# Two moves in TensorE's queue of a selective-scan kernel: u * D opens a pair's sum, and two halves of a convolution go ahead of transposes

### What does this kernel compute?

```python
u, z = split(xn @ in_w.T)
u = silu(conv1d(u, conv_w) + conv_b)                 # causal, 4 taps
x_dbl = u @ xproj_w.T                                # gives dt, B, C
dt = softplus(x_dbl[..., :16] @ dt_w.T + dt_b)
h = exp(dt * A) * h + dt * B * u                     # scan over time, 16 states
y = sum_n(h_n * C_n) + u * D                         # u * D is the skip term
out = (y * silu(z)) @ out_w.T
```

### Which lines change?

Three moves in TensorE's queue, with the same instructions: u * D of a pair now runs when the pair opens, behind the wait for y_gated and ahead of the wait for the first weighed state, and its products clear the banks in place of the first transposes. The second half (taps 2 and 3) of the next chunk's block 1 goes ahead of the transposes of loop step 9 instead of behind them, and that of block 3 ahead of those of step 14.

```diff
             def add_skip(c, pair):
...
                         pe.matmul(y_block(t, m2), u_s[slot_of(c)][:, m, t * P:(t + 1) * P], skip[:, d, m, :],
-                                  start=False, stop=False, skip_group_check=True)
+                                  start=(t % 2 == 0 and m2 == 0), stop=False, skip_group_check=True)
 
             def reduce_state(c, i):
...
                 if opens:
                     need(pe, y_gated, PAIRS * c + i // NST)
+                    add_skip(c, i // NST)
                 wait_weighed(pe, n)
...
-                                       is_transpose=True, start=(opens and t % 2 == 0 and m2 == 0),
+                                       is_transpose=True, start=False,
...
             def side(c, i):
...
-                    if i == 9:
-                        project_u(x_, 1, SIDE_B, range(2, 4))
...
-                    if i == 14:
-                        project_u(x_, 3, SIDE_B, range(2, 4))
...
             for c in range(NCH):
                 for i in range(UNITS):
+
+                    if c + 1 < NCH and i == 9:
+                        project_u(c + 1, 1, SIDE_B, range(2, 4))
+                    if c + 1 < NCH and i == 14:
+                        project_u(c + 1, 3, SIDE_B, range(2, 4))
                     if not on_pool(unit(c, i)):
                         reduce_state(c, i)
                     if i >= REDUCE_LAG and on_pool(unit(c, i - REDUCE_LAG)):
                         reduce_state(c, i - REDUCE_LAG)
-                    if i % NST == SKIP_AT:
-                        add_skip(c, i // NST)
                     side(c, i)
```

More of the change, by code:

```diff
@@ L77 @@
 REDUCE_LAG = 2
-SKIP_AT = 5
 TAKE_AT = 1
```

### Where does the old version spend its time?

One profiled execution on the slowest core, in us unless ns is written; L12 is line 12 of the kernel. 1 busy time (PEld: TensorE's weight loads), 2 busy tenths in 40 slices (PEclk: granted clock), 3 DMA queues, 4 the chain that ended last, 5 costly groups with the idle time before them and its releaser, 6 DMA issues.

```text
span 1164.7 us, 13195 instructions
## 1 busy us (share of the span) xinstructions
PE 978.5 (84%) x4436; PEld 659.5 (57%) x4436; DVE 957.7 (82%) x1079; ACT 667.6 (57%) x1111; POOL 897.4 (77%) x419
## 2 busy tenths in 40 slices
PE   7879868986997599779977997799675788989998
PEld 5455546555755465556456555655464566666654
DVE  4878989899989998998989899989899988534231
ACT  3876864576468546765775476558665752323332
POOL 4689899889979998999899989988999866310000
PEclk8879978987998799779978987898788899999999
DMA  8335454444445444344445544443574421000011
GB/s 263 109 109 169 128 165 153 148 147 145 154 136 172 151 162 152 137 154 150 157 146 164 162 147 137 153 163 129 161 253 146 139 67 42 1 0 1 1 37 37
DMA packets 86032, 149.82 MB, mean 129 GB/s; under 512 B 12018, under 2 KB 17992, under 8 KB 85674
## 3 DMA queue, kind: packets, MB, share of 16 engines
q1 hardware_dynamic: 85132, 148.38, 39.3%
q10 hardware_dynamic: 832, 0.60, 0.2%
HBM read 146.33 MB, written 2.62 MB: 128 GB/s over the span
## 4 chain that ended last, share of the span: by engine, by line
PE 52%; DVE 21%; issue 8%; ACT 8%; POOL 6%; DMA 4%; SPq 0%; POOLq 0%; DVEq 0%; ACTq 0%
PE psum L727 17%; PE psum L796 11%; DVE psum L1654 10%; PE psum L1106 5%; PE psum L772 4%; DVE state L1661 4%; DVE state L1654 4%; DMA b_bc<-bc_scratch 3%; PE psum L1037 3%; POOL state L583 3%; PE psum L1013 3%; PE psum L735 2%; POOL state L602 2%; ACT psum L1269 2%; PE psum L829 2%
## 5 line engine op out<-in xcount | busy, mean ns | idle before, releaser
L583 POOL TENSOR_TENSOR state<-dtu,b_bc 128x1024 f32<-128x1024 f32 x255 | 594.7, 2361 | 8.9 <-PE psum L796 8.8
L796 PE MATMUL psum<-ident,state 128*128 128x128 f32 x2048 | 314.6, 312 | 152.0 <-DVE state L1661 120.4
L796 PEld LDWEIGHTS psum<-ident,state 128*128 128x128 f32 x2048 | 276.5, 162 | 244.9 <-DVE state L1661 109.1
L1269 ACT ACTIVATE psum<-dt,a_neg 128x512 f32<-128x512 f32 x512 | 331.9, 682 | 144.0 <-DVE state L1661 113.1
L602 POOL TENSOR_TENSOR state<-state,c_bc 128x1024 f32<-128x1024 f32 x88 | 207.5, 2358 | 50.5 <-issue 27.1
L1654 DVE TENSOR_TENSOR_SCAN psum<-psum,state 128x512 f32<-128x512 f32 x168 | 195.9, 1211 | 25.5 <-ACT psum L1269 20.4
L1654 DVE TENSOR_TENSOR_SCAN psum<-psum,carry,state 128x512 f32<-128x512 f32 x168 | 206.0, 1272 | 9.3 <-ACT psum L1269 8.9
L1661 DVE TENSOR_TENSOR state<-psum,c_bc 128x1024 f32<-128x1024 f32 x168 | 205.6, 1224 | 5.3
L727 PE MATMUL psum<-normT,fold_w 128*128 128x512 f32 x448 | 201.5, 592 | 0.2 <-ACT normT L1206 0.2
L727 PEld LDWEIGHTS psum<-normT,fold_w 128*128 128x128 f32 x448 | 80.5, 190 | 81.5 <-issue 81.5
L1654 DVE TENSOR_TENSOR_SCAN state<-psum,carry,state 128x512 f32<-128x512 f32 x88 | 107.8, 1267 | 5.1 <-ACT psum L1269 5.1
(11 more groups left out here) (153 smaller groups left out, 1064.7 us busy)
## 6 DMA issues: line engine op xcount, KB each, us to landing
b_bc<-bc_scratch SPq DMA_DIRECT2D x256, 256.0 KB, 3.7
c_bc<-bc_scratch SPq DMA_DIRECT2D x256, 256.0 KB, 3.7
w<-in_w SPq DMA_DIRECT2D x2, 1024.0 KB, 7.1
out<-resid SPq DMA_DIRECT2D x8, 256.0 KB, 2.2
conv_bc<-in_f_conv_w SPq DMA_DIRECT2D x1, 1024.0 KB, 9.8
conv_bc<-in_b_conv_w SPq DMA_DIRECT2D x1, 1024.0 KB, 9.3
proj_w<-in_proj_w SPq DMA_DIRECT2D x1, 654.5 KB, 5.7
ids<-in_ids SPq DMA_DIRECT2D x2, 256.0 KB, 6.0
```

Of the source, the lines that this page charges most:

```text
L583: pool.tensor_tensor(state[:, n % RING, :, :], dtu_s[slot_of(c)][:, 2 * pair:2 * pair + 2, :], b_bc[:, r, :].unsqueeze(1).to_broadcast([P, ...
L796: mm = pe.matmul(y_block(t, m2), state[:, n % RING, m2, t * P:(t + 1) * P], ident[:, :], is_transpose=True, start=(opens and t % 2 == 0 an ...
L1269: act.activation(banks[:, m2, :], dt_s[slot_of(c)][:, m, :], ACT.Exp, scale=a_neg[:, d, q, m:m + 1]).then_inc(decay_ready, 1)
```

### What were the times without the change?

| | |
|---|---|
| time, median of 3 | 1163.73 us (1163.71 to 1163.74) |
| profiled execution, its time / its span | 1166.54 us / 1164.7 us |
| TensorE busy | 978.5 us (84%) |
| VectorE busy | 957.7 us (82%) |
| GpSimd busy | 897.4 us (77%) |
| ScalarE busy | 667.6 us (57%) |
| granted TensorE clock, mean | 0.892 |

### Faster or slower?

Change in run time: -1.4%.

The changed kernel took 1149.32 us (median of 4, 1148.19 to 1150.12) against 1163.74 us: a ratio of 0.986, 95% interval 0.9837 to 0.9883, or 14.4 us less. The profiled execution has a span of 1147.1 us against 1164.7 us, 17.6 us less: that of the kernel before took 1166.54 us, 2.8 us above its median.

What follows compares the result with a forecast made beforehand. It took TensorE's backlog from u * D to the gate, with no idle time, as the bound; 1.4 and 1.3 us in seven chunks gave 19 us, less 1 us a chunk given back, leaving 12 us: 1152 us, range 1142 to 1161.

Steps and rivals of the forecast that it cites:

- u * D out of the backlog: TensorE's queue before a pair's gate: u * D, 1.95 us, leaves its front; the gate's wait of 1.32 us gains.
- u * D at the opening: Opening of the sum, where TensorE idled 6.08 us: opening transposes come about 1 us later, with idle time behind them.
- The taps: Taps of blocks two and four pass 1.04 us of transposes each; with u * D's move this covers the second block's SiLU wait, 1.37 us.
- A state buffer freed later, ahead of GpSimd's need: Shifted transposes free a state buffer up to 2.7 us later, still before GpSimd needs it.
- Given back at the second opening, 1 us a chunk: Second opening, TensorE busy: u * D delays the z and dt products, and ScalarE waits for them, 1 us a chunk.
- The sum: 1.4 us and 1.3 us in each of seven chunks, 19 us; 12 us left after 1 us a chunk given back.

### Why the prediction came out right, and where it was wrong

**The main cause.** The time fell because u * D left the stretch in which TensorE has no slack. From the second half of a chunk's out projection to the gate of its first pair (VectorE's take_y, which needs the pair's finished sum), TensorE works through transposes, u * D and eight half blocks of taps without a break, in each of the six chunks that do this behind another chunk. A window of the kernel before, beginning just after TensorE takes up the second half of the out projection:

```profile
637.00:679.00 42.00, 42.00 (x187) 25.91 (x186) 37.69 (x32) 20.05 (x29) 38.96 (x18) 1.00 0.49 161
```

TensorE is busy for 42.00 of 42.00 us at the full clock, VectorE for 37.69 us. Here TensorE sets the time, though over the whole Mamba layer (58 to 960 us) VectorE is busy for 829.78 us and TensorE for 745.71 us. u * D takes 1.95 us in it (the work behind it begins 1.79 us after it) and can run elsewhere. With u * D moved alone, and the taps left as they were, the kernel took 0.9832 of its time (0.9817 to 0.9848); with the taps moved alone, 0.9991 (0.9973 to 1.0009). With u * D moved in the first pair alone it took 0.9855, so the second pair, in whose eight halves TensorE is busy for only 318 of 428 us, hardly counts.

VectorE pays for the missing slack by waiting. In the six first halves with taps (from one gate to the next) it is busy for 317 us in every kernel, and waits 33.5 us before, 20.2 us with u * D moved alone, 33.6 us with the taps moved alone and 18.8 us with both. With u * D moved alone its waits for ScalarE's decays there fell from 19.0 to 7.5 us, as ScalarE's own waits for the taps of the second block fell from 15.3 to 4.6 us; VectorE's waits at the gate stayed at 9.0 us.

**u * D out of the backlog: right, but not by the gate's wait.** The prediction took u * D's 1.95 us out of the front of the queue before the gate. Take the first half of a chunk, from one gate to the next, in which the next chunk's taps are made. With u * D at the opening, these six took 337.17 us in all, and with u * D at the opening and once more at unit 5 346.95 us: 1.63 us each. In the last chunk, which makes no taps, the second u * D made no difference (57.32 and 57.31 us). The prediction let the gate's wait shrink by 1.3 us a chunk; over the whole kernel it went from 12.0 to 13.0 us with u * D moved alone, and to 17.7 us with all three moves.

**u * D at the opening: a larger delay than predicted, and a benefit that was missed.** The prediction let it delay the opening transposes by about 1 us, with idle time behind them. They begin 1.27 us behind the gate's end before the change and 2.9 to 3.6 us behind it after, 1.6 to 2.4 us later. In the chunk whose timeline the prediction read, the first transposes behind the opening ones (of the gated output) begin 3.00 us after the gate's end before and 4.46 us after; at the out projection both are level again, 7.89 and 7.91 us behind it. In the other five the out projection even begins earlier, 9.5 to 10.0 us behind the gate's end before and 7.9 to 9.1 us after, in spite of the added work. What was not foreseen is that the opening earns something. TensorE idles some 6 us there and comes back at 1.2 GHz, half its clock. Before, this lasted through the second group of transposes in five of the six halves with taps, as here (granted clock 0.50 from 623.2 to 626.6 us):

```profile
623.22 1.94 PE L796 MATMUL psum<-ident,state 128*128 128x128 f32 x8 [6.25 <-DVE state L1661]
624.95 1.06 PE L763 MATMUL psum<-ident,zT 128*128 128x128 f32 x4
626.76 3.63 PE L796 MATMUL psum<-ident,state 128*128 128x128 f32 x16 [0.75 <-DVE state L1661]
```

and with u * D moved alone the slow work is u * D itself (granted clock 0.50 from 613.8 to 617.4 us), and that group runs at 2.4 GHz (1.00 from 619.2 to 621.1 us):

```profile
613.81 3.78 PE L784 MATMUL psum<-skip,u 128*128 128x128 f32 x16 [4.83 <-DVE zT L1668]
617.38 1.54 PE L796 MATMUL psum<-ident,state 128*128 128x128 f32 x8
618.76 0.60 PE L762 MATMUL psum<-ident,zT 128*128 128x128 f32 x4
619.19 1.91 PE L796 MATMUL psum<-ident,state 128*128 128x128 f32 x16
```

The group takes 1.91 instead of 3.63 us. The Trainium skill, page "TensorE: Matmul & The Clock Gate", section "HAM oscillation — how this bites in real kernels", describes this: a wait between groups of matmuls drops the clock, and each next group starts slow; the trace agrees, with the granted clock of 0.50 behind 6.25 us of idle time. By the formulas of the section "Back-to-back issue gap" on the same page of the Trainium skill the two spacings for 128 columns have a ratio of 1.91 (an estimate from the page); the trace agrees in the ratio of the two durations, 3.63 / 1.91 = 1.90, while each spacing here (0.21 and 0.11 us) is about twice the formula's.

With u * D both at the opening and at unit 5, the kernel still took 0.9924 of its time; with u * D left out altogether it took 0.9875, and was slower than with it at the opening. So of the 19 us that moving u * D brought on that chip (1167.0 to 1148.0 us), 10.5 to 14.2 us are u * D leaving the queue, and 4.8 to 8.9 us are work put at the opening, depending on which is done first (the kernel with both ran on another chip, and the spread of the runs goes into these figures; by the six halves alone the second part is 1.9 to 4.0 of 13.8 us). That the clock can bring the latter is shown by the kernel without u * D, whose first halves took 55.9 us at 0.83 to 0.88 of the clock and 57.2 us at 0.66 to 0.68 with the same instructions of TensorE; that nothing else adds to it was not tried.

**The taps: wrong.** The prediction let the taps of blocks two and four pass 1.04 us of transposes each and counted the shorter wait of the second block's SiLU, 1.4 us a chunk, as gain, with the gate's 1.3 us on top. The waits did shorten: those of the second block, 17.4 us over seven chunks before, fell to 8.7 us with u * D moved alone and to 4.0 us with the taps moved as well. But the step from 8.7 to 4.0 us brought no time. The SiLU's wait and the gate's are two views of one queue, and the sum counted it twice. The gate needs the transposes of the pair's last unit, and ahead of them stands the same work in either order; with the taps moved alone the SiLUs waited 30.1 - 24.0 = 6.1 us less and the gate 18.2 - 12.0 = 6.2 us more. The prediction said of the gate that "the same transposes still stand ahead of it"; it should have said so of the whole chunk.

**A state buffer freed later, ahead of GpSimd's need: wrong, without cost.** With the taps moved alone GpSimd's waits for the transposes that free its buffers rose from 17.6 to 33.6 us; VectorE's waits for GpSimd's states hardly did (13.2 and 13.5 us).

**Given back at the second opening, 1 us a chunk: wrong.** The second halves of the chunks (from the gate of pair 0 to that of pair 1) did not get longer; their sum over eight went from 428.30 to 425.69 us. ScalarE's waits for z fell a little, from 11.8 to 10.2 us.

**The sum.** 19 us less 7 us gave 12 us, and 14.4 us were measured. That the faster kernel comes from u * D leaving the backlog was foreseen; that the size came out was luck, by errors that cancel: the gate's and the taps' shares and the loss at the second opening were not there, and the clock's share was not counted. The 1.4 us were also read in the chunk where the second block's wait is shortest (1.37 us; 2.06 to 2.91 us in the six others), and the sum took seven chunks where six gain: the first chunk's first half makes taps too, and its gate came at 120.78 us before and 120.80 us after.

### What carries over to other kernels?

Two waits of different engines for the same engine are not two gains: add up the work that stands ahead of the last wait, and only what leaves that sum, or is moved ahead of an idle gap, counts. Reordering inside a stretch in which an engine has no idle time moves the wait from one waiter to the next. Work that is ready and depends on nothing belongs where its engine idles anyway, and for TensorE, as here, at the head of a burst, where it takes the slow clock in place of work that others wait for.

### What was not expected of the hardware?

In the kernel without u * D, the same instructions of TensorE behind nearly the same idle time (5.56 and 5.45 us) found the second group of transposes at 1.97 us once and at 3.68 us another time, and the first halves of the chunks alternated between 55.9 and 57.2 us. TensorE's own order and idle time just before thus do not settle alone when its clock comes back. The chunks are not alike in all: the second halves ahead of these two openings took 53.7 and 51.8 us, and ScalarE had 10 and 14 instructions in the 14 us. What decides it stays open. The kernel before spread over 1161.3 to 1169.2 us on one chip, while it had kept to 1163.71 to 1163.74 us in its first three executions. The mean granted clock goes with that spread: the nine of 13 executions at 1166.9 us and above had 0.882 to 0.886, the four below 0.892 to 0.897. Which of the two is the cause was not tried.
